# Windowed attention of the first stage: channels by half and head, groups projected in pairs, softmax in SBUF, another order of the vector work

**Profile.** The page is one execution under the profiler, slowest core; times in us unless marked ns, Lnnn a source line. Parts: engine busy times, 40 slices in busy tenths (PEclk is TensorE's granted clock), DMA queues, the critical chain, the costliest instruction groups (busy, mean ns, idle before and its releaser), DMA issues. The chain is left out here.

```text
span 1531.9 us, 37590 instructions; the slowest of 8 cores (1498.6 to 1531.9 us)
## 1 busy us (share of the span) xinstructions
PE 1358.9 (89%) x12187; PEld 803.0 (52%) x12187; DVE 1166.3 (76%) x2134; ACT 977.9 (64%) x1983; POOL 424.0 (28%) x495
## 2 busy tenths in 40 slices
PE   5999887599999999999997987379999999999948
PEld 4776554144444333333333544368888888886512
DVE  4677557589999998887756354189999999999834
ACT  3566655166666666767764443159999999999530
POOL 5788513500000000000002224434444343441112
PEclk9999898599999999999997989589999999999969
DMA  6100039805230000000000000000000000000000
GB/s 82 19 4 4 3 97 248 190 21 91 60 89 1 1 2 1 2 1 1 2 1 17 1 7 13 21 1 1 1 1 1 1 1 1 1 1 1 0 1 12
DMA packets 41125, 38.56 MB, mean 25 GB/s; under 512 B 32578, under 2 KB 37571, under 8 KB 40420
## 3 DMA queue, kind: packets, MB, share of 16 engines
q1 hardware_dynamic: 38698, 29.26, 8.9%
q0 software_dynamic: 1952, 6.44, 1.8%
q10 hardware_dynamic: 288, 0.46, 0.1%
HBM read 22.92 MB, written 13.22 MB: 24 GB/s over the span
## 5 line engine op out<-in xcount | busy, mean ns | idle before, releaser
L1012 DVE TENSOR_REDUCE t_mx<-t_ps 128x1 f32<-128x454 f32 (+1 forms) x721 | 417.7, 626 | 66.2 <-PE t_ps L812 49.9
L1136 ACT ACTIVATE rows<-t_ps 128x832 f32<-128x832 f32 (+7 forms) x550 | 334.6, 655 | 148.3 <-PE t_ps L831 144.8
L1620 DVE TENSOR_REDUCE nmx_all<-c_ps 128x1 f32<-128x912 f32 (+3 forms) x416 | 379.7, 974 | 29.8 <-PE c_ps L1539 28.0
L1708 ACT ACTIVATE c_ps<-c_ps,nmx_all 128x912 f32<-128x912 f32 (+3 forms) x416 | 372.4, 901 | 32.2 <-DVE nmx_all L1620 30.7
L1539 PE MATMUL c_ps<-c_stackq,c_stackk 128*128 128x456 f32 (+2 forms) x1456 | 358.2, 385 | 11.6 <-DVE c_stackk L1613 7.1
L1539 PEld LDWEIGHTS c_ps<-c_stackq,c_stackk 128*128 128x128 f32 (+1 forms) x1456 | 252.2, 187 | 83.1 <-issue 61.5
L812 PE MATMUL t_ps<-Ks,Qs 96*128 96x454 bf16 (+1 forms) x700 | 249.2, 369 | 21.3 <-DVE t_mx L1012 19.3
L831 PE MATMUL t_ps<-Qs,Ks 99*128 99x416 bf16 (+7 forms) x1100 | 227.3, 290 | 7.8 <-ACT rows L1136 4.2
L843 PE MATMUL t_ps<-rows,V 128*17 128x416 f32 (+6 forms) x2200 | 190.5, 416 | 0.7 <-ACT rows L1136 0.6
L831 PEld LDWEIGHTS t_ps<-Qs,Ks 99*128 99x128 bf16 (+1 forms) x1100 | 97.0, 99 | 106.7 <-issue 61.0
L812 PEld LDWEIGHTS t_ps<-Ks,Qs 96*128 96x128 bf16 x700 | 64.8, 97 | 159.2 <-issue 142.9
(11 more groups left out here) (245 smaller groups left out, 1649.3 us busy)
## 6 DMA issues: line engine op xcount, KB each, us to landing
Ks<-k_parts SPq DMA_DIRECT2D x3, 1188.0 KB, 14.1
k_parts<-XH SPq DMA_DIRECT2D x9, 288.0 KB
Ks<-k_parts SPq DMA_DIRECT2D x3, 792.0 KB, 8.1
h_rows<-rows SPq DMA_DIRECT2D x2, 896.0 KB, 6.2
v_rows<-V SPq DMA_DIRECT2D x2, 850.0 KB, 25.5
h_rows<-rows SPq DMA_DIRECT2D x2, 768.0 KB
XH<-in_w_qk SPq DMA_DIRECT2D x1, 1536.0 KB
Qs<-q_parts SPq DMA_DIRECT2D x6, 208.0 KB, 7.2
```

Of the source, the lines that this page charges most:

```text
L1012: dve.tensor_reduce(mx[:, t % 2, h, k:k + 1], pb[:, 5 + n % RING, 0:min(KU, N - k * KU)], AX.X, ALU.max, negate=True).then_inc(mu_free, 1)
L1136: act.activation(prob[0:m, s % 2, 2 * pair:2 * pair + 2, 0:w], scored[:, :, 0:w], ACT.Exp).then_inc(p_full, 1)
L1620: dve.tensor_reduce(nmx_all[0:w, G, n:n + 1], block_of(w, n % UT), AX.XY if len(places(n % UT)) == 2 else AX.X, ALU.max, negate=True).then ...
L1708: act.activation(scores, scores, ACT.Exp, bias=nmx_all[0:w, G, n:n + 1], accum_out=es_all[0:w, G, n:n + 1]).then_inc(exp_done, 1)
```

**Timings so far.**

| what | value |
|---|---|
| time, median of 3 runs | 1538.09 us (1535.58 to 1541.21) |
| profiled execution: its own time, span of its slowest core | 1533.49 us, 1531.9 us |
| spans of the 8 cores | 1498.6 to 1531.9 us |
| busy over the whole span | PE 89%, DVE 76%, ACT 64%, POOL 28% |
| busy from 100 to 120 us, inside the first stage | PE 18.73, DVE 14.71, ACT 13.44, POOL 16.71 us |
| granted TensorE clock in that stretch | 1.00 |
| start of the first and of the last group's "result" matmuls | 22.7 us and 184.5 us |

**Computes.**

```python
qkv = x @ w1.T + b1                      # 64 channels, then rolled by (-2, -2)
# windows of 4x4 pixels, 14 x 14 windows per image, 8 heads of 8 channels
wei = einsum(Q, K) / sqrt(8) + pos_emb   # 16 x 16 scores per window and head
wei += masks on the last row and column of windows
out = softmax(wei) @ V                   # then a projection with w2 and b2
```

**Modification.** Channels are laid out on the partitions by half and then head, where they were by head and then half, so one 64-column matmul replaces two of 32 columns, and a group of the upper and one of the lower half of the picture are projected together into two PSUM banks. Groups now alternate between the upper and the lower half. The scores have one PSUM bank; the sum with the bias goes to an SBUF tile, and the maximum, subtraction, exponential, sum and product read it there. VectorE's instructions for two groups are interleaved, the bias addition of a group's projection is issued two groups ahead, and GpSimd and VectorE no longer wait for the instruction just issued. The loads of the first picture are grouped otherwise, and ScalarE moves the output copy ahead of the copy of the probabilities.

```diff
+        biased = sb("biased", [P, 2, 2, NH, WT])
         prob = sb("prob", [P, 2, 2, NH, WT])
         stat = sb("stat", [P, 3, 2 * NH])
         vw = sb("vw", [P, 2, HW, P])
         pt = sb("pt", [P, 2, 2 * P])
         mixed = sb("mixed", [P, 2 * P])
-        p_proj = ps("proj", [P, 512])
-        p_s = ps("s", [P, 2, 512])
+        p_proj = ps("proj", [P, 2, 512])
+        p_s = ps("s", [P, 512])
...
+        PIECES = (((0, 0, 8, 2), (C, 0, 8, LOW)), ((0, 8, 16, 10), (C, 8, 16, LOW + 8)),
+                  ((0, 16, SIDE // 2, 18), (C, 16, SIDE // 2 - 2, LOW + 16), PICTURE[2]))
+        PIECE_OF = {0: 0, 2: 1, 4: 2}
+
+        def place(g):
+
+            n, low = divmod(g, 2)
+            b, r = divmod(n, HW)
+            return b, low * HW + r, low * C, r * WS * SIDE
...
-                def project(g):
-                    wait(pe, qkv_ready, g)
-                    if g in PIECE_OF:
-                        k = PIECE_OF[g]
-                        pe.wait_ge(x_in[k], 32 * len(PIECES[k]))
-                    b, r = divmod(g, WR)
-                    lane, at = r // HW * C, b * HALF_T + r % HW * WS * SIDE
-                    rows = X[lane:lane + C, at:at + WS * SIDE].rearrange("c (r w s) -> c w r s", r=WS, s=WS)
+
+                def project(n):
+
+                    wait(pe, qkv_ready, 2 * n)
+                    if n in PIECE_OF:
+                        pieces = PIECE_OF[n]
+                        pe.wait_ge(x_in[pieces], 32 * len(PIECES[pieces]))
+                    if n == HW:
+                        pe.wait_ge(loaded, 16 * (2 * len(PICTURE) * (NS - 1) + len(consts) + 2))
+                    b, _, _, at = place(2 * n)
+                    at += b * HALF_T
                     for s in range(3):
-                        for heads in range(2):
-                            for half in range(2):
-                                to = heads * C + half * C // 2
-                                last = pe.matmul(p_proj[to:to + C // 2, s * HT:(s + 1) * HT], w1[lane:lane + C, s, heads * C // 2:(heads + 1) * C // 2],
+                        for half in range(2):
+                            for low in range(2):
+                                lane, to = low * C, half * C
+                                rows = X[lane:lane + C, at:at + WS * SIDE].rearrange("c (r w s) -> c w r s", r=WS, s=WS)
+                                last = pe.matmul(p_proj[to:to + C, low, s * HT:(s + 1) * HT], w1[lane:lane + C, s, :],
                                                  rows[:, half * HW:(half + 1) * HW], start=True, stop=True, tile_position=(lane, to))
                     last.then_inc(proj_done, 1)
                 def scores(g):
+
+                    if g == 0:
+                        pe.wait_ge(zeroed, 1)
                     pe.wait_ge(kexp_ready, g + 1)
                     pe.wait_ge(q_ready, g + 1)
-                    wait(pe, p_ready, g - 1)
+                    wait(pe, added, g)
                     for w in range(HW):
                         r0, c0 = w % 4 * 2 * WT, w // 4 * P
-                        last = pe.matmul(p_s[r0:r0 + 2 * WT, g % 2, c0:c0 + P], q[:, g % 2, w, :, :].rearrange("p t q -> p (t q)"),
+                        last = pe.matmul(p_s[r0:r0 + 2 * WT, c0:c0 + P], q[:, g % 2, w, :, :].rearrange("p t q -> p (t q)"),
                                          kexp[:, g % 2, w, :, :].rearrange("p h k -> p (h k)"), start=True, stop=True, tile_position=(0, r0))
...
                 project(0)
                 for i in range(ROWS_A + 3):
-                    if i + 1 == WR:
-                        pe.wait_ge(loaded, 16 * (2 * len(PICTURE) * (NS - 1) + len(consts) + 2))
-                    if i + 1 < ROWS_A:
-                        project(i + 1)
                     if 2 <= i < ROWS_A + 2:
                         turn(i - 2)
                     if i >= 3:
                         back(i - 3)
+                    if i % 2 == 0 and i + 2 < ROWS_A:
+                        project(i // 2 + 1)
                     if i < ROWS_A:
                         scores(i)
                         values(i)
...
-                scored = lambda g: p_s[:, g % 2, 0:2 * P].rearrange("q (t h k) -> q t h k", t=2, h=NH)
-                biased = lambda g: p_s[:, g % 2, 2 * P:4 * P].rearrange("q (t h k) -> q t h k", t=2, h=NH)
-                rows_of = lambda g: p_s[:, g % 2, 2 * P:4 * P].rearrange("q (r k) -> q r k", k=WT)
+                scored = p_s[:, 0:2 * P].rearrange("q (t h k) -> q t h k", t=2, h=NH)
+                rows_of = lambda g: biased[:, g % 2].rearrange("q t h k -> q (t h) k")
                 wide = lambda i: stat[:, i, :].unsqueeze(2).to_broadcast([P, 2 * NH, WT])
 
                 def inputs(g):
 
-                    dve.wait_ge(proj_done, g + 1)
+                    dve.wait_ge(proj_done, g // 2 + 1)
                     wait(dve, vexp_ready, g - 1)
-                    dve.tensor_tensor(qkv[:, g % 2, :, :], p_proj[:, 0:3 * HT].rearrange("p (s t) -> p s t", s=3),
+                    dve.tensor_tensor(qkv[:, g % 2, :, :], p_proj[:, g % 2, 0:3 * HT].rearrange("p (s t) -> p s t", s=3),
                                       b1[:].unsqueeze(2).to_broadcast([P, 3, HT]), ALU.add).then_inc(qkv_ready, 1)
 
+                def add(g):
+                    dve.wait_ge(s_done, g + 1)
+                    dve.tensor_tensor(biased[:, g % 2], scored, bias[:, place(g)[1], :, :].unsqueeze(2).to_broadcast([P, 2, NH, WT]),
+                                      ALU.add).then_inc(added, 1)
+
+                def top(g):
+                    dve.wait_ge(added, g + 1)
+                    dve.tensor_reduce(stat[:, 0, :], rows_of(g), AX.X, ALU.max).then_inc(topped, 1)
+
                 def shift(g):
-
-                    dve.wait_ge(s_done, g + 1)
-                    low.link(dve.tensor_tensor(biased(g), scored(g),
-                                               bias[:, g % WR, :, :].unsqueeze(2).to_broadcast([P, 2, NH, WT]), ALU.add))
-                    low.link(dve.tensor_reduce(stat[:, 0, :], rows_of(g), AX.X, ALU.max))
+                    dve.wait_ge(topped, g + 1)
                     dve.tensor_tensor(rows_of(g), rows_of(g), wide(0), ALU.subtract).then_inc(shifted, 1)
 
+                def total(g):
+                    dve.wait_ge(exp_done, g + 1)
+                    dve.tensor_reduce(stat[:, 1, :], rows_of(g), AX.X, ALU.add).then_inc(summed, 1)
+
+                def invert(g):
+                    dve.wait_ge(summed, g + 1)
+                    dve.reciprocal(stat[:, 2, :], stat[:, 1, :]).then_inc(inverted, 1)
+
                 def norm(g):
-                    dve.wait_ge(exp_done, g + 1)
-                    own.link(dve.tensor_reduce(stat[:, 1, :], rows_of(g), AX.X, ALU.add))
-                    own.link(dve.reciprocal(stat[:, 2, :], stat[:, 1, :]))
+                    dve.wait_ge(inverted, g + 1)
                     wait(dve, pt_done, g - 1)
                     dve.tensor_tensor(prob[:, g % 2].rearrange("q t h k -> q (t h) k"), rows_of(g), wide(2), ALU.mult).then_inc(p_ready, 1)
 
-                def positions():
-
-                    dve.wait_ge(bias_in, 32)
-                    own.link(dve.tensor_tensor(bias[:], bias[:], unmet[:], ALU.add))
-
                 inputs(0)
+                inputs(1)
+                dve.wait_ge(bias_in, 32)
+                dve.tensor_tensor(bias[:], bias[:], unmet[:], ALU.add).then_inc(bias_set, 1)
+                dve.wait_ge(bias_set, 1)
                 for i in range(ROWS_A + 1):
-                    if i + 1 < ROWS_A:
-                        inputs(i + 1)
-                    if i == 0:
-                        positions()
+                    if i < ROWS_A:
+                        add(i)
+                    if i >= 1:
+                        total(i - 1)
+                    if i < ROWS_A:
+                        top(i)
+                    if i >= 1:
+                        invert(i - 1)
+                    if i < ROWS_A:
+                        shift(i)
                     if i >= 1:
                         norm(i - 1)
-                    if i < ROWS_A:
-                        shift(i)
+                    if i + 2 < ROWS_A:
+                        inputs(i + 2)
...
                     spread(q, g, 0, scale, 2, q_ready)
-                    pool.wait_ge(q_ready, g + 1)
                     spread(kexp, g, 1, mask, NH, kexp_ready)
-                    pool.wait_ge(kexp_ready, g + 1)
                     wait(pool, vw_done, g - 1)
                     spread(vexp, g, 2, near, NH // 2, vexp_ready)
-                    pool.wait_ge(vexp_ready, g + 1)
...
+                picture(act, 0, PIECES[0][1:], x_in[0])
...
                 def exps(g):
                     act.wait_ge(shifted, g + 1)
-                    act.activation(p_s[:, g % 2, 2 * P:4 * P], p_s[:, g % 2, 2 * P:4 * P], ACT.Exp).then_inc(exp_done, 1)
+                    act.activation(biased[:, g % 2], biased[:, g % 2], ACT.Exp).then_inc(exp_done, 1)
...
```

(62 more changed lines are left out.)

**Forecast.** GpSimd was taken to bound the kernel before; after, a 4.4 us loop (+16 us over 41 intervals) or, with the SBUF tile's waits, 4.8 us a group (+33). Likeliest between, nearer the second: 1564 us, range 1545 to 1582.

**After the run.** The edit cost 1.3% of the run time.

| | before | after |
|---|---|---|
| time, median | 1536.84 us (1531.7 to 1541.21, 6 runs) | 1557.97 us (1554.21 to 1667.24, 6 runs) |
| ratio of after to before | | 1.0132, 95% interval 1.0096 to 1.0169 |
| profiled execution: its own time, span of its slowest core | 1533.49 us, 1531.9 us | 1557.12 us, 1555.6 us |
| first scores matmul starts (median of the 8 cores) | 12.6 us | 14.2 us |
| interval between the scores of two groups, mean of the 41 | 3.95 us | 4.37 us |

What follows compares the result with a forecast made beforehand.

Steps and rivals of the forecast that it cites:

- Where the kernel is bound: First stage before: GpSimd, busy 16.71 of 20 us, sets the 3.82 us group; the rest is mostly waits on itself.
- The 3.3 us that GpSimd alone would allow: First stage after: with GpSimd's waits on its own last instruction dropped, about 3.3 us a group if nothing else limits.
- The ring through scores, product and transposes: First stage after: six VectorE instructions, transposes, half a projection pair, next scores and two hand-overs close a 4.4 us loop.
- VectorE's part: The loop's vector instructions, five of 0.42 us and one of 0.25, counted as 2.4 us.
- That this ring is what slows the changed kernel: First stage: the loop through scores, product and transposes alone adds 16 us over the 41 intervals.
- The hold: First stage: subtraction, with both operands in SBUF, waits for the end of GpSimd's three products, 3.2 us; 4.8 us a group.
- The sum: Whole change over 41 intervals of 3.95 us: +16 us by the first loop alone, +33 with the second; likeliest 1564 us.

**Why the direction and the size came out as forecast, and where the reasons missed.**

The forecast was 1564 us (1545 to 1582) and a slower kernel with a chance of 0.83; measured were 1557.97 us against 1536.84, ratio 1.0132 (1.0096 to 1.0169). The main cause is the softmax tile's move from PSUM to SBUF. VectorE's subtraction and product then read two SBUF operands and are held while GpSimd's products run. With the small second operand put in PSUM, so that this can't happen, the changed kernel took 1545.94 us, 12 less, and its first stage ended 12.5 us earlier of the 21.4 it had lost. With only the tile moved in the kernel before, the time went from 1535.67 to 1567.75 us.

- **Where the kernel is bound.** The forecast said that GpSimd set the pace of before, 3.2 us of work and waits on itself in 3.82. Right: without those waits the kernel before fell from 3.95 to 3.76 us a group, and its time from 1535.85 to 1530.92 us. The 3.3 us that GpSimd alone would allow was not reached, and TensorE was busy 19.77 of 20 us at 3.76.
- **The ring through scores, product and transposes.** The forecast counted it as 4.4 us (4.33 before rounding). It is real: with only the product moved behind the subtraction in the kernel before, the interval rose to 4.43 us and the time from 1538.27 to 1555.52. In the changed kernel it was over-sized. With the small operand in PSUM and so no hold, it took 3.94 us in the steady stretch and 4.07 over all groups. The term that failed is VectorE's part, counted as the sum of durations, 2.35 us. When no instruction waits for the one just issued, they start 0.33 us apart though each lasts 0.42, so the six take 1.94 us from the first start to the last end (107.34 to 110.02 us in the trace after, less the 0.74 for which the product was held). The 0.41 us too much is the whole difference from 3.94.
- **That this ring is what slows the changed kernel.** The ring is on the path: the transposes wait for the product in nearly every group, and the holds lengthen it. But that opening it would make the kernel faster failed, and two runs showed it. With the scores issued ahead of the transposes the interval stayed at 4.38 us. With VectorE's order undone it was 4.39 with the hold and 4.05 without. Other rings of nearly the same length take its place: one through the hold (projection's bias addition, q, kexp, subtraction held until kexp ends, exponential, sum: 4.34 us), and one that the new ScalarE order closed (exponential, output copy, probabilities, result, mixed copy, values copy: 3.81 and 4.05 us in two groups in a row). With both of those taken out and VectorE's order undone the interval was 3.87 us.
- **The hold.** The forecast took it from one pair of rows of a later stage, a VectorE instruction of 0.58 us (it called it a product; it is a subtraction) that lasted 3.67 beside one of GpSimd. It was right in kind and too large in size. It had the subtraction wait for the end of all three GpSimd products, 3.2 us, and priced the whole as 4.8 us a group. In the trace after the subtraction or the product waits for one GpSimd product at most, 1.21 us instead of 0.43 in the longest case, and a long wait comes in about every second group; the held time averages 0.20 us for the subtraction and 0.15 for the product, and a group took 4.37. In the kernel before with the tile in SBUF 0.43 us became 1.62 on average for the product, and the sum and the maximum stayed at 0.42. The Trainium skill, page "SBUF — State Buffer", section "Who interferes with whom", says that a VectorE instruction with two SBUF inputs contends with a GpSimd one that reads SBUF, and that a reduction never does. The traces agree on both.
- **The sum.** +26 us was forecast, +21 measured, and the nearness is in part luck: its errors go opposite ways. The forecast meant about 0.6 us a group over 41 intervals; it was 0.42. It also set steady lengths against 3.95 us, a mean that has the slow start in it, where the steady stretch of before takes 3.82. And it left out the ends of the stage: the first scores come at 14.2 us instead of 12.6 (the first projection at 9.29 instead of 7.92 on core 1, both after loads), and the last result trails the last scores by 10.1 us instead of 7.7. These 4 us hid a part of the over-priced interval.

Put side by side, the runs give the group's interval in steps: 3.95 us before, 3.76 without GpSimd's waits on itself, 3.87 for the changed kernel with the hold, VectorE's order and ScalarE's order all taken out, 4.05 with ScalarE's order back, 4.07 with VectorE's too, and 4.37 with the hold. So the hold is the largest step, and it also hides the gain of the dropped waits. The steps hold for this sequence; in another one they could differ, as the rings are nearly of one length.

What stays open: without the hold 0.12 us a group and the 4 us of start and end remained against before. ScalarE's order of before gave 0.18 us a group, but it was tried only together with VectorE's order and the hold's removal, so its share in the change as it stands isn't known. The paired projection, the single scores bank and the alternation of the halves were not tried by themselves; the 0.11 us between 3.76 and 3.87 is what they and the rest of the change come to in that sequence. The 3 to 4 us of the later stages are open too.

**What to carry to other kernels.**

Before a tile moves from PSUM to SBUF, count the SBUF inputs of every VectorE instruction on it, and look for GpSimd products beside it; one small operand left in PSUM was enough here to be free of the hold. A ring is a chain of waits through several engines that comes back to its own start one group later. When a loop over several engines has a pace that no engine explains, list all rings with their lengths, since opening the longest gives only its distance to the second. And length is counted by how far apart instructions start, not by how long each is drawn.

**What the runs showed of the hardware that was not expected.**

- The hold makes a dependency that no semaphore shows. It ends with GpSimd's instruction, and the engines fall in step: in the kernel before with the tile in SBUF the product was issued 0.23 us into kexp in group after group and ended 0.28 us after it, so 0.43 us of work cost 1.76. The subtraction, which also has two SBUF operands, averaged 0.48.
- It works both ways: the instruction that starts while the other one runs takes longer. In the changed kernel vexp, started 0.04 us after the subtraction, took 1.18 us where it takes 0.93. With VectorE's order undone, kexp started 0.39 us into the product and vexp 0.57 us into the subtraction, and they took 1.89 us instead of 1.71 and 1.11 instead of 0.93, in each group of the steady stretch. Where the product started 0.23 us into kexp, kexp kept its 1.71.
- A broadcast operand of 16 values per partition counts as an SBUF input like a full one: with it in SBUF subtraction and product averaged 0.63 and 0.57 us, and with it alone put in PSUM both were back at 0.42.
- VectorE's instructions of 256 columns that do not wait for the one before start 0.32 to 0.35 us apart (107.34, 107.69, 108.01 us after), though each is drawn 0.41 long. With a wait on the one before between them it is 0.52 (99.79, 100.31, 100.83 us in the kernel before with the tile in SBUF).
